# Pads issued behind batch 2's second rows, turns no longer behind the copies of the shared sums, Gelu's halves awaited singly, and 18 extra products in a gap

**Trace summary.** One profiled execution on the slowest core, in us unless ns is written; L12 is line 12 of the kernel. 1 busy time (PEld: TensorE's weight loads), 2 busy tenths in 40 slices (PEclk: granted clock), 3 DMA queues, 4 the chain that ended last, 5 costly groups with the idle time before them and its releaser, 6 DMA issues.

```text
span 273.7 us, 5405 instructions
## 1 busy us (share of the span) xinstructions
PE 172.0 (63%) x1333; PEld 114.2 (42%) x1334; DVE 199.2 (73%) x943; ACT 139.0 (51%) x334; POOL 109.5 (40%) x169
## 2 busy tenths in 40 slices
PE   1591039997000002493577963669999999998991
PEld 0340013433000001372323321249999999997640
DVE  2852999999990870789597999428888788883045
ACT  4551028991000304139987645127888878874031
POOL 8400040000000003351678887712777777776200
PEclk9998558999655555555567998659999999999998
DMA  6003989611212000001112213453233332100355
GB/s 197 17 1 97 109 240 333 153 19 28 58 29 59 4 0 1 2 2 40 38 40 80 77 49 117 165 136 92 64 110 92 100 89 74 36 15 4 90 217 153
DMA packets 34562, 22.08 MB, mean 81 GB/s; under 512 B 15251, under 2 KB 30577, under 8 KB 34533
## 3 DMA queue, kind: packets, MB, share of 16 engines
q1 hardware_dynamic: 31062, 16.18, 23.1%
q0 software_dynamic: 2496, 4.24, 4.7%
q10 hardware_dynamic: 975, 1.33, 1.5%
HBM read 12.57 MB, written 9.03 MB: 79 GB/s over the span
## 4 chain that ended last, share of the span: by engine, by line
PE 38%; DVE 31%; POOL 7%; issue 6%; DMA 6%; ACT 6%; SPq 4%; DVEq 1%; ACTq 0%; POOLq 0%
PE bank L1051 8%; PE bank L1052 8%; PE bank L1053 8%; DVE arena_b L1218 7%; POOL sorted_dram L698 5%; DVE edge L1209 4%; DVE arena_f L1213 3%; DVE arena_c L1210 3%; PE bank L1155 3%; ACT x_sb L824 2%; PE bank L1100 2%; DVE arena_f L1220 2%; SPq L562 2%; PE bank L948 2%; PE bank L950 1%
## 5 line engine op out<-in xcount | busy, mean ns | idle before, releaser
L734 POOL DMA_INDIRECT expert_dram<-arena_d,arena_f x46 | 49.4, 1074 | 27.1 <-issue 16.3
L896 ACT ACTIVATE arena_f<-bank,tile_bias 128x256 f32<-128x256 f32 x92 | 36.2, 474 | 2.9 <-PE bank L1053 2.3
L1051 PE MATMUL bank<-arena_a,up_hi 128*128 128x256 f16 (+1 forms) x108 | 33.6, 311 | 4.4 <-ACT x L813 2.2
L1051 PE MATMUL bank<-down_hi,arena_d 128*128 x184 | 32.8, 220 | 1.2 <-DVE arena_g L1518 1.2
L1052 PE MATMUL bank<-arena_a,up_hi 128*128 128x256 f16 (+1 forms) x108 | 33.4, 309 | 0.0
L1053 PE MATMUL bank<-arena_a,up_lo 128*128 128x256 f16 (+1 forms) x108 | 33.3, 308 | 0.0
L1518 DVE TENSOR_TENSOR arena_g<-arena_f,arena_d 128x512 f16<-128x512 f32 x46 | 31.9, 693 | 1.6
L1053 PE MATMUL bank<-down_hi,arena_g 128*128 x184 | 32.6, 219 | 0.0
L1052 PE MATMUL bank<-down_lo,arena_d 128*128 x184 | 32.6, 219 | 0.0
L984 PE MATMUL bank<-arena_b,minus_one 128*128 (+1 forms) x26 | 3.9, 184 | 42.6 <-issue 42.6
L671 POOL COPY met_at<-arena_b 32x3 f16 (+1 forms) x26 | 3.9, 181 | 66.6 <-DVE arena_b L1278 62.4
(11 more groups left out here) (257 smaller groups left out, 457.2 us busy)
## 6 DMA issues: line engine op xcount, KB each, us to landing
arena_f<-sorted_dram SPq DMA_DIRECT2D x23, 130.0 KB, 2.3
arena_d<-in_L_ffn_up_w SPq DMA_DIRECT2D x6, 256.0 KB, 5.7
arena_d<-in_L_ffn_down_w SPq DMA_DIRECT2D x5, 256.0 KB, 5.7
sorted_dram<-padding SPq DMA_DIRECT2D x9, 130.0 KB, 2.2
x_sb<-in_x SPq DMA_DIRECT2D x4, 256.0 KB, 4.6
arena_c<-row_and_place SPq DMA_DIRECT2D x4, 256.0 KB, 2.6
arena_b<-expert_dram SPq DMA_DIRECT2D x4, 256.0 KB, 4.7
arena_c<-expert_dram ACTq DMA_DIRECT2D x4, 256.0 KB, 5.3
```

The costliest lines, as they stand in the source:

```text
L734: pool.indirect_dma_start(out=expert_dram.ap(), in_=y_row[:, j % Y_SLOTS, n, :], in_offset=None, out_offset=bass.IndirectOffsetOnAxis(ap=p ...
L896: last = act.activation(hid[:, k, m, cols], banks[UP_BANK + HALVES * k + m][:, cols], ACT.Gelu, bias=bias, scale=1.0 / WSCALE)
L1051: pe.matmul(o, a_hi, b_hi, start=start, stop=False)
```

**Timings so far.**

| what | us |
|---|---|
| time, median of 3 (274.52 to 275.29) | 275.2 |
| the profiled execution: its own time / its span | 275.35 / 273.7 |
| TensorE busy over the span (share) | 172.0 (63%) |
| VectorE busy | 199.2 (73%) |
| ScalarE busy | 139.0 (51%) |
| GpSimd busy | 109.5 (40%) |
| mean granted TensorE clock, as a share of full speed | 0.802 |
| a load of a sorted tile, issue to landing (median of 23) | 2.3 |
| the last late scatter on GpSimd: start to end | 177.88 to 178.84 |
| TensorE busy from 200 to 250 us | 48.81 of 50.00 |

**Task.**

```python
x = x + _L0_xattn_ref(ctx_1024, _layernorm(x))        # DTW alignment, 77 context rows
x = x + _L0_ffn_ref(_layernorm(x), ...)

def _L0_ffn_ref(x, gate_w, bias, up_w, up_b, down_w, down_b, sw_up, sb_up, sw_down, sb_down):
    scores = sigmoid(xf @ gate_w + bias)                       # xf: 2048 x 128, 8 experts
    top_scores, top_idx = top_k(scores, 2)
    top_scores = top_scores / (sum(top_scores) + 1e-06)
    w = zeros((T, E)).at[arange(T)[:, None], top_idx].add(top_scores)
    hact = gelu(einsum('th,ehi->tei', xf, up_w) + up_b)        # 128 -> 512
    eo = einsum('tei,eih->teh', hact, down_w) + down_b         # 512 -> 128
    combined = einsum('teh,te->th', eo * 0.1, w)
    shared = (gelu(xf @ sw_up + sb_up) @ sw_down + sb_down) * 0.1
    out = shared + combined
    return out / (max(abs(out), axis=-1) + 1e-06)
```

**Modification.** Six edits. The 8 run-time pads are issued behind the second rows of batch 2 and ahead of those of batch 3. GpSimd makes the last low rows of batch 3 after all early scatters instead of ahead of the last two. In the shared expert's last batch ScalarE instead of VectorE casts chunks 12 and 15. TensorE does 18 products of 512 columns, whose result nothing reads, between the sums of batch 2 and batch 3. The wait for the copies of the shared sums stands ahead of `up(1)` instead of ahead of the first turn, and VectorE copies the first turned tile ahead of clearing the bias tile. `down` waits for each half of the Gelu results by itself.

```diff
--- before.py
+++ after.py
@@ -404,6 +404,7 @@
         Y_BANKS = 5, 6
         SPLIT_BANKS = 5, 6
         WALK_BANK = 4
+        WARM = 18
         SPARE_BANK = 4
         TERM_BANKS = 7, 4
         BOUNDS_BANK = 7
@@ -462,7 +463,7 @@
                                  ).then_inc(by_token_in[b], 16)
 
         def cast_by_dve(n):
-            return n >= 3 and n % 3 == 0
+            return 3 <= n < (B - 1) * NCH and n % 3 == 0
 
         def casts_by_act(n):
             return sum(not cast_by_dve(k) for k in range(n + 1))
@@ -557,9 +558,10 @@
                 sp.wait_ge(row_lo_by_pool, 1 + HALVES * b)
                 sp.dma_start(row_and_place2[:, batch_tiles(b), 0:H], row_and_place[:, batch_tiles(b), 0:H]
                              ).then_inc(second_in[b], 16)
-            sp.wait_ge(ends_ready, 1)
-            for e in range(E):
-                pad(bass.ds(sp.value_load(end_row[0:1, e:e + 1], min_val=0, max_val=PAD_ROW - ET), ET))
+                if b == EARLY_BATCHES - 1:
+                    sp.wait_ge(ends_ready, 1)
+                    for e in range(E):
+                        pad(bass.ds(sp.value_load(end_row[0:1, e:e + 1], min_val=0, max_val=PAD_ROW - ET), ET))
 
             sp.wait_ge(table_ready, 2)
             sp.wait_ge(early_scattered, 16 * TOP * EARLY_BATCHES * TPB)
@@ -721,9 +723,8 @@
             pool.wait_ge(slots_ready, TOP + 2)
             scatter(1, TPB, TPB + PARTS, early_scattered)
             low_rows(3 * TPB)
-            scatter(1, TPB + PARTS, 2 * TPB + PARTS, early_scattered)
+            scatter(1, TPB + PARTS, 3 * TPB, early_scattered)
             low_rows(3 * TPB + PARTS)
-            scatter(1, 2 * TPB + PARTS, 3 * TPB, early_scattered)
             for k in range(TOP):
                 scatter(k, EARLY_BATCHES * TPB, TILES, late_scattered)
 
@@ -1064,6 +1065,10 @@
                              True, True).then_inc(s_up_done, 1)
 
             def shared_down(b):
+                if b == B - 1:
+                    pe.wait_ge(s_hid_ready, b * NCH + 1)
+                    for c in range(WARM):
+                        pe.matmul(banks[GATES_BANK][:], up_hi[:, 0:P], up_hi[:, 0:S], start=True, stop=True)
                 pe.wait_ge(s_hid_ready, (b + 1) * NCH)
                 pe.wait_ge(x2_ready, B)
                 if b >= 2:
@@ -1118,9 +1123,10 @@
             def down(j, k):
 
                 first = pe.snap(column_reg[k], min_val=0, max_val=(E - 1) * I)
-                pe.wait_ge(hid_ready, j * HALVES + HALVES)
                 for n in range(PARTS):
                     for c in range(NCH):
+                        if n == 0 and c % (NCH // HALVES) == 0:
+                            pe.wait_ge(hid_ready, j * HALVES + c // (NCH // HALVES) + 1)
                         w = bass.ds(first + c * P, P)
                         m, q = c // (NCH // HALVES), c % (NCH // HALVES)
                         h = slice(q * ET + n * P, q * ET + (n + 1) * P)
@@ -1129,12 +1135,13 @@
                 mm.then_inc(y_done, 1)
 
             shared()
-            pe.wait_ge(accT_ready, B)
             for j in range(SLOTS):
                 turn(j, j)
             for j in range(EXPERT_TILES + SLOTS):
                 if j >= SLOTS:
                     down(j - SLOTS, j % SLOTS)
+                if j == 1:
+                    pe.wait_ge(accT_ready, B)
                 if j < EXPERT_TILES:
                     up(j, j % SLOTS)
                 if j + SLOTS < EXPERT_TILES:
@@ -1518,8 +1525,8 @@
                     dve.tensor_tensor(hid_lo[:, k, m, :], hid[:, k, m, :], hid_hi[:, k, m, :], ALU.subtract
                                       ).then_inc(hid_ready, 1)
 
+            keep_turned(0, 0)
             dve.memset(bias_of_tile, 0.0).then_inc(bias_cleared, 1)
-            keep_turned(0, 0)
             for j in range(EXPERT_TILES):
                 hid_halves(j, j % SLOTS)
                 if j + SLOTS < EXPERT_TILES and j % 2 == 0:
```

**Estimate beforehand.** The prediction took SyncE's queue to bound the kernel around 165 to 181 us. Its terms, 6.9 + 2.0 + 0.3 - 0.9 = 8.3 us saved, gave 267.0 us, range 265.0 to 270.2.

**Outcome.** New time over old: 0.9713, so faster.

The changed kernel takes 267.84 us (median of 9, 266.25 to 268.43) against 275.25 us (median of 10) of the kernel before: ratio 0.9713, 95% interval 0.9688 to 0.9738, faster by 7.4 us. The prediction was 267.0 us, range 265.0 to 270.2.

The account below looks back on a forecast made before the run.

Parts of the forecast that it names:

- The pads leave the path: SyncE's queue: pads issued once batch 2's low rows are there, at 153.1, would end near 164 us, off the path.
- The way to be slower that I had named: Pads beside the early scatters slow GpSimd's queue, late scatters land 10 us later, tiles from the sixth wait: 277 us; slower 0.03.
- `up(0)` 6.9 us earlier: First expert product on TensorE: after the sums end at 173.2, turn, copy and `up(0)` follow at 174.5, 6.9 us earlier.
- Full clock for the sums: Batch 3's shared sums on TensorE: extra products keep the clock at full speed, so they last 2.6 us instead of 4.5.
- 2 us from the clock in the first tiles: First expert tiles, before at granted clock 0.50: full speed gives about 2 us more, less the wait for Gelu's halves.
- 0.9 us given back to the late scatters: Sixth tile waits for late scatters still ending near 179: a loss of perhaps 0.5 to 1 us, 0.9 in the sum.
- Halves awaited singly, 0.3 us: Last tile's `down`: waiting for each half of the Gelu results by itself gives 0.3 us.

**Why the prediction was right, and which of its terms were off.**

**The main cause, shown.** Two engines' queues held the first expert tile (its turn and its first product, `up(0)`) to the same few microseconds: SyncE's, which issued eight pads (8.89 us) ahead of the first load, and TensorE's, which idled 5.47 us and then ran nine of the twelve products of the shared expert's last sums at half clock. Only freeing both gives the whole gain. With only the pads moved ahead and GpSimd's low rows moved behind the early scatters the kernel took 273.13 us against 276.2 of before on the same chip (3.7 us less in the profile, measured from a common point ahead of the stage); with everything but that part, 274.63 us (0.4 us less in the profile); with both, 267.84 us against 275.25 (7.9 us less in the profile). In the profiles the two parts alone add to 4.1 us, so 3.8 us of the 7.9 come only from having both. By the ratios of the median times they give 1.12% and 0.56%, both together 2.87%, so 1.19%, about 3.3 us, come only from having both.

**The pads leave the path: right.** I reckoned that they would end near 164 us, that GpSimd's last low rows would then hold the loads, and that the first load would land 1 us ahead of the end of the sums. The pads ran from 155.7 to 164.3, the first load went out at 171.12 instead of 177.36, and the first turn followed the sums without a wait. The way to be slower that I had named, pads slowing the scatters beside them, did not come: the four early scatters before the last two took 0.98, 1.47, 0.96 and 0.96 us beside the pads and the same within 0.01 without them. The last two, behind the pads, took 1.44 and 1.20 us instead of 1.01 and 0.96. With the pads as before and all else changed they took 1.27 and 1.17 us, with everything changed but the two casts 1.17 and 0.95, so a good part of this goes with the move of the casts to ScalarE; why is not shown.

**`up(0)` 6.9 us earlier: mis-sized.** It started 5.5 us earlier, 6.1 counted from the common point. I had let `up(0)` follow the first turn. The second turn stands ahead of it in TensorE's order and waited 0.91 us for its own load, until 175.02. GpSimd was behind my reckoning by about as much: its last low rows took 1.18 us, not the 0.79 of before, and the two early scatters ahead of them 0.67 us more. With the eight late scatters held back by 2.84 us of idle GpSimd work, the second turn waited only 0.33 us and `up(0)` came 32.1 us after the common point instead of 32.7, though the first load went out no earlier. So part of the wait is that the second load landed later beside the late scatters.

**Full clock for the sums: right, but I credited only the products.** The 12 products of the last sums took 2.6 us instead of 4.5, spaced 0.215 us at a granted clock of 1.00 (2.4 GHz). Before, nine of them were spaced 0.43 us. Without the 18 extra products TensorE idled 4.32 us, the granted clock went to 0.50 (1.2 GHz), the sums took 5.1 us and the end came 1.6 us later in the profile (269.75 us). With the products kept but two casts back on VectorE, the idle time behind the products was 2.17 us instead of 0.49, the clock fell 0.9 us into the sums, and the end came 2.8 us later (270.21 us). So in the traced executions the products hold the clock through the sums only where the casts' move brings the sums right up behind them. I had priced that move at 1.1 us, the two casts themselves; with it the sums started 1.8 us earlier. The ratios of the median times put less on each: 0.8 us for the products and 1.7 for the casts' move, with intervals that overlap that of the changed kernel. One run in four of each was about as fast as the changed kernel, and it had the higher mean granted clock: 0.820 against 0.810 and 0.811 in the other three without the products (267.79 us against 269.72 to 270.25), 0.823 against 0.816 with the casts back (267.98 against 270.01 to 270.54). That fits a clock that stayed up through the sums in those two runs. It is not shown: only one execution of each kernel was traced, and the changed kernel's own runs range from 0.819 to 0.828 without the faster ones having the higher clock throughout.

The Trainium skill, page "TensorE: Matmul & The Clock Gate", section "Part 1: The HAM clock gate", gives two states of the array clock, 1.2 GHz by default and 2.4 GHz when warm, with starts of back-to-back 512-column products 426.7 and 215.7 ns apart. This case's traces agree: 0.43 and 0.215 us.

**2 us from the clock in the first tiles: size right, not kept.** By the fourth turn the changed kernel was 7.7 us ahead, 2.2 more than at `up(0)`. In the three kernels with early loads but sums partly or wholly at half clock (only the pads and low rows moved, no extra products, casts back on VectorE) `up(0)` also ran at full clock (0.28 us for 256 columns). With the pads put back and the products kept, the first turn ran at half clock behind 6.32 us of idling (0.61 us for four products). So this term belongs to the idling that the late loads had made, 3.3 us before the change, and not to the products. Of the 7.7 us, 1.3 were lost again by the seventh turn.

**0.9 us given back to the late scatters: 1.3, and mostly for another reason.** 0.9 of the 1.3 us went before the fifth turn, where TensorE waited for the halves of Gelu's results, which my sum names but does not price, and 0.5 between the fifth and seventh. Ahead of the sixth turn it idled 0.35 us for a load that waited for the last late scatter, which took 3.69 us to land. Delaying the late scatters until that landing came 1.8 us later moved the end of the traced execution by 1.8 us (269.50 us); in a kernel where the first turn waits for the copies of the shared sums, TensorE had no wait for the sixth load at all and the time was the same, 268.02 us. So the scatters are level with TensorE, not ahead of it. The Trainium skill, page "DMA: Bandwidth & Descriptors", section "Anatomy of one DMA — SWDGE (gpsimd) path", puts the cost of a DMA on that path at about 2.0 us plus its bytes over 436e9 a second; for 128 rows of 520 bytes (a load of 256 such rows moves 130 KB) that is an estimated 2.15 us. The landings here, 2.28 and 3.69 us, lie above it.

**Halves awaited singly, 0.3 us: 0.5.** The last Gelu ran 6.8 us earlier than before and the first matmul of the final sums 7.26 us earlier (244.38 against 251.64), so the last tile's `down` gave 0.47. Another 0.4 us came back between the seventh turn and the last Gelu, which my sum did not have. Put together, 5.5 + 2.2 - 1.3 + 0.4 + 0.5 = 7.3 us is the fall of the span, against the 8.3 of my sum. The first term alone was 1.4 us too large (0.8 from the common point) and the loss 0.4 too small; 0.8 us of gains larger than forecast or not forecast made up for part of it, so that the forecast came within 0.8 us is in part luck.

**What no run separated.** The copy of the first turned tile ahead of the clearing, and the halves' wait, were not tried alone. The move of the low rows was tried only together with the pads.

**What to carry to other kernels.**

When two queues end within a few microseconds of each other, one fix can show half the gain or hardly any: in the profiles moving the pads gave 3.7 us, everything else, on TensorE's side, 0.4, both 7.9. Filler products paid here only where the idle time left behind them was short: with 0.49 us left the clock held, with 2.17 us it still fell. Before counting an earlier start, look at what stands next in the engine's order, here the second turn and its load, and at the next transfer behind it, here the late scatters, which now end level with TensorE.

**What the hardware showed unexpectedly.**

The granted clock fell in the middle of work. With the casts back on VectorE TensorE had 18 products (4.05 us), 2.17 us of idling, and then back-to-back products; the spacing went from 0.215 to 0.43 us after four of the twelve, at 173.3 us, and the stretch from 174 to 175 us was at 0.50 with TensorE busy throughout. It was back at 1.00 by 177 us. The landing of one scatter of 128 rows varied from 2.28 to 3.69 us between two profiles, a difference as large as most of the effects measured here.
